# In the first two slot passes VectorE instead of ScalarE copies the turned layer-norm rows out of PSUM, and GpSimd alone makes the low halves of the exponentials

## The chip, the cores and the metric

The kernel runs on the eight cores of one Trainium2 chip, every core with the same program. Each core has its own 128 of the 1024 tokens placed first, computes what all tokens need by itself (there is no exchange between cores), and writes the 128 rows that are its own. The metric is the time of one execution in microseconds of device time, that of the slowest core. Engines are TensorE (PE in the rows, PEld its weight loads), VectorE (DVE), ScalarE (ACT), GpSimd (POOL) and SyncE (SP).

## What is computed

Two gated blocks on x (1024 x 128) with a context of 6404 x 128. The part that this change touches is the first cross-attention, a slot attention with the softmax over the slots (which are the 1024 tokens) and three passes:

```python
Pn = rmsnorm(P, input_norm_w)                  # P: the context, 6404 rows
k_proj, v_proj = Pn @ Wk.T, Pn @ Wv.T
for _ in range(3):
    sn = rmsnorm(slots, slot_norm_w)
    scores = einsum('bkd,bmd->bkm', sn @ Wq.T, k_proj) * SCALE
    attn = softmax(scores, axis=-2)            # over the slots
    attn = attn / (sum(attn, axis=-1) + EPS)
    updates = einsum('bkm,bmd->bkd', attn, v_proj)
    slots = gru_cell(updates, slots, ...)
```

After it come a feed-forward with routed experts, the second cross-attention (16 heads, over the layer norm of the same context) and a second feed-forward. The layer norm of the context, and its transpose, are made beside the three slot passes.

## The kernel before

`slot_attention` runs three passes over the context, in 51 tiles of 128 rows (`UT`). In the first two passes a tile j is worked on against all 1024 slots:

- TensorE makes its scores (`scores`, lines 658 to 660): 2 halves of 512 slots, each the sum of three products of float16 high and low parts, into one of two pairs of PSUM banks.
- VectorE takes the maximum of the tile's rows (`shift`, line 896) and turns it into the shift of the exponent (line 899).
- ScalarE makes the exponentials of 1024 columns with their sum (`exps`, line 784) into one of R = 4 buffers `e`.
- VectorE takes the reciprocal of the sum (`scaled`, line 907). ScalarE scales the context rows with it and rounds them to float16, `vh` (line 790). VectorE makes the remainder `vl` (line 916), with the rows and `vh` as inputs, both in SBUF.
- The low halves of the exponentials, `el` = `e` less its upper 16 bits, are shared: VectorE makes the first `CUT` = 192 columns (line 913, ahead of `vl`), GpSimd the other 832 (line 876). For the last two tiles the cut is at 608.
- TensorE adds the value products (`values`): three thirds of 8 products each, which read `vh` (line 668), `vl` (line 672) and `el` (line 679).

Each even tile up to 44 also carries one tile of layer-norm work in passes one and two (23 tiles a pass): ScalarE makes the high half (`ln_high`, line 776) and GpSimd a float32 copy (line 848, `ctx_ln_f`) and the low half (line 852). One step later TensorE turns both halves into the single bank 7 (`turn_ln`, lines 688 and 689); it waits for `nl_ready`, and for `nt_done`, which says that the tile before has left the bank. Four steps after its own, the turned tile is copied out of PSUM to `n_t`, 256 columns in float16 (`turned_ln`, line 771).

The order on each engine is the program's. TensorE: `values(j)`, `scores(j+3)`, and in odd steps the turn of tile j-1. VectorE: `shift(j+1)`, `scaled(j)`. ScalarE: `exps(j)`, `rows_high(j)`, then in even steps `turned_ln` of tile j-4 and `ln_high(j)`. GpSimd: `el` of j, then in even steps `ln_low(j)`. Scores of tile j wait until the exponentials of j-2 are done. The third pass serves only the core's own 128 tokens, has an order of its own, and carries the last 5 layer-norm tiles.

Of the kernel before, what the change touches and what calls it, by code (L numbers as in the profile page):

```python
# [9 lines left out]
ALU = mybir.AluOpType  # L10
# [4 lines left out]
P = 128  # L15
# [7 lines left out]
UT = -(-M // P)  # L23
# [21 lines left out]
def top(ap):  # L45

    return ap.bitcast(BF16).rearrange("p (n b) -> p b n", b=2)[:, 1, :]
# [6 lines left out]
def tile(i):  # L54
    return slice(P * i, P * i + P)
# [508 lines left out]
def slot_attention(k, scope, sq):  # L564


    nc, ps, slots = k.nc, k.ps, k.slots
    wvi = k.wvi
    whh = [k.slot_w[:, D * (6 + n):D * (7 + n)] for n in range(3)]
    qh, ql, e, el, t, slots_ready = sq.qh, sq.ql, sq.e, sq.el, sq.t, sq.slots_ready  # L570
    LEAD = 3

    CUT, LAST_CUT = 192, 608

    def cut(j):

        return CUT if j < UT - 2 else LAST_CUT

    mx, nb, sums, rec = (k.sb(f"slot_{n}", [P, R, 1], FP32, scope) for n in ("mx", "nb", "sums", "rec"))
    vh, vl = (k.sb(n, [P, R, D + 1], FP16, scope) for n in ("slot_vh", "slot_vl"))  # L580
# [8 lines left out]
    n32_ready, nh_ready, nl_ready, nt_ps, nt_done = (  # L589
        k.sem(f"cn_{n}") for n in ("n32", "nh", "nl", "nt_ps", "nt_done"))  # L590
# [14 lines left out]
    def own_only(it):  # L605
        return it == LAST

    def tiles(it):
        return range(1 if own_only(it) else TT)

    def halves(it):
        return [slice(0, TO)] if own_only(it) else [half(0), half(1)]

    def gates_before(it):
        return 2 * it

    def u_on_act(i):

        return i // 3 == 1
# [8 lines left out]
    def pair(it, j):  # L628
        return score_banks(it)[j % len(score_banks(it))]

    def ln_tile(it, j):

        return LN_TILES[it].get(j)

    def ln_bank(it):
        return 5 if own_only(it) else 7

    with nc.Block() as block:
# [117 lines left out]
        @block.scalar  # L756
        def _(act):
            for it in range(NITER):
                n0, own = it * UT, own_only(it)
                if it:  # L760
                    act.preload_act_table(ACT.Ln)
                    for h in range(2):
                        sq.square(act, it, h)
                    sq.roots(act, it, (0, 1))
                    sq.highs(act, it)

                def turned_ln(n):
                    if n is None:
                        return
                    act.wait_ge(nt_ps, n + 1)  # L770
                    act.activation(k.n_t[:, n, :, :], ps[:, ln_bank(it), 0:2 * P].rearrange("p (a n) -> p a n", a=2),
                                   ACT.Copy).then_inc(nt_done, 1)

                def ln_high(n):
                    if n is not None:
                        act.activation(k.n_rows[:, n, 0, :], k.rows[:, n, 0:D], ACT.Identity, bias=k.lnm[:, n:n + 1],
                                       scale=k.lnr[:, n:n + 1]).then_inc(nh_ready, 1)

                def exps(j):
                    b = pair(it, j)  # L780
                    act.wait_ge(nb_ready, n0 + j + 1)
                    if j >= R:
                        act.wait_ge(pv_done, n0 + j - R + 1)
                    act.activation(e[:, j % R, :].rearrange("p (h n) -> p h n", h=2), ps[:, b:b + 2, :],  # L784
                                   ACT.Exp, bias=nb[:, j % R, :], accum_out=sums[:, j % R, :]).then_inc(exp_done, 1)

                def rows_high(j):

                    act.wait_ge(rec_ready, n0 + j + 1)
                    act.activation(vh[:, j % R, :], k.rows[:, j, :], ACT.Copy, scale=rec[:, j % R, :]).then_inc(vh_ready, 1)  # L790

                if own:
                    for j in range(UT + 1):
                        if j < UT:
                            exps(j)
                        if j >= 1:
                            rows_high(j - 1)
                        turned_ln(ln_tile(it, j - 6))
                        ln_high(ln_tile(it, j))
                else:  # L800
                    for j in range(UT):
                        exps(j)
                        rows_high(j)
                        turned_ln(ln_tile(it, j - 4))
                        ln_high(ln_tile(it, j))
                act.preload_act_table(ACT.Sigmoid)
                if it == 0:
                    act.activation(k.tg[:, :], k.gates[:, :], ACT.Tanh)

                r, z, hn_r, n_t, u_t, z_not = t  # L810
                g0, width = gates_before(it), halves(it)[0].stop
                last = len(halves(it)) - 1

                def new(h, at):
                    act.wait_ge(rh_ready, g0 + h + 1)
                    act.activation(n_t[:, at], hn_r[:, at], ACT.Tanh, bias=k.cols[:, C_BIN:C_BIN + 1]).then_inc(n_ready, 1)

                if not own:
                    act.wait_ge(den_ready, it + 1)
                    for i in tiles(it):  # L820
                        if u_on_act(i):
                            act.activation(n_t[:, tile(i)], acc[i][:, 0:D], ACT.Copy, scale=den[:, 1, i:i + 1]).then_inc(u_act, 1)
                for h, at in enumerate(halves(it)):
                    act.wait_ge(ut_ps, g0 + h + 1)
                    act.activation(u_t[:, at], ps[:, GN + h, 0:width], ACT.Copy).then_inc(ut_sb, 1)
                for h, at in enumerate(halves(it)):
                    act.wait_ge(r_ps, g0 + h + 1)
                    act.activation(r[:, at], ps[:, GR + h, 0:width], ACT.Sigmoid, bias=k.bsum[:, 0:1]).then_inc(r_ready, 1)
                    if h:
                        new(h - 1, halves(it)[h - 1])  # L830

                    act.wait_ge(z_ps, g0 + h + 1)
                    act.activation(z[:, at], ps[:, GZ + h, 0:width], ACT.Sigmoid, bias=k.bsum[:, 1:2]).then_inc(z_ready, 1)
                    act.activation(z_not[:, at], ps[:, GZ + h, 0:width], ACT.Sigmoid, bias=k.zbias_neg[:, :], scale=-1.0)
                new(last, halves(it)[last])
            act.preload_act_table(ACT.Sqrt)
# [47 lines left out]
        def _(dve):  # L884
            m_chain, g_chain = Chain(dve, m_dve), Chain(dve, g_dve)
            for it in range(NITER):
# [6 lines left out]
                def shift(j):  # L893
                    q, b = j % R, pair(it, j)
                    dve.wait_ge(s_ready, n0 + j + 1)
                    m_chain(dve.tensor_reduce(mx[:, q, :], ps[:, b:b + 2, :], AX.XY, ALU.max))  # L896
                    if j >= R:
                        dve.wait_ge(exp_done, n0 + j - R + 1)
                    dve.tensor_scalar(nb[:, q, :], mx[:, q, :], -1.0, LIFT, ALU.mult, ALU.add).then_inc(nb_ready, 1)  # L899

                def scaled(j):
                    q = j % R
                    dve.wait_ge(exp_done, n0 + j + 1)
                    if j >= R:

                        dve.wait_ge(pv_done, n0 + j - R + 1)
                    dve.reciprocal(rec[:, q, :], sums[:, q, :]).then_inc(rec_ready, 1)  # L907
                    if own:
                        if j % 2:
                            dve.tensor_tensor(el[:, q, 0:TO], e[:, q, 0:TO], top(e[:, q, 0:TO]), ALU.subtract).then_inc(el_dve, 1)  # L910
                        return
                    at = slice(0, cut(j))
                    dve.tensor_tensor(el[:, q, at], e[:, q, at], top(e[:, q, at]), ALU.subtract)  # L913
                    dve.wait_ge(rec_ready, n0 + j + 1)
                    dve.wait_ge(vh_ready, n0 + j + 1)
                    dve.scalar_tensor_tensor(out=vl[:, q, :], in0=k.rows[:, j, :], scalar=rec[:, q, :],
                                             in1=vh[:, q, :], op0=ALU.mult, op1=ALU.subtract).then_inc(vl_ready, 1)

                ahead = 2 if own else 1
                for j in range(ahead):  # L920
                    shift(j)
                for j in range(UT):
                    if own:
                        scaled(j)
                    if j + ahead < UT:
                        shift(j + ahead)
                    if not own:
                        scaled(j)


                r, zh, hn_r, n_t, u_t, z_not = t
# [691 lines left out]
```

## Time and profile before

| what | value |
| --- | --- |
| time, median of 3 runs | 866.59 us (862.67 to 867.59) |
| the profiled execution, its own time | 866.42 us |
| its span on the slowest core (first to last instruction) | 864.7 us |
| spans of the eight cores | 858.4 to 864.7 us |
| TensorE busy | 817.3 us, 95% |
| VectorE, ScalarE, GpSimd busy | 598.1, 491.4, 462.8 us |
| line 876, GpSimd's share of `el` | 158.0 us in 102 instructions |
| line 913, VectorE's share of `el` | 97.8 us in 102 instructions |

The first pass runs from about 55 to 201 us of the span and the second from about 225 to 371 us. Busy time of TensorE is modelled from the starts of its products, so distances between starts tell more than lengths. The granted clock of TensorE is 9 tenths or more all through, but for one of the 40 slices, at the very start (8).

### The profile page before, as it was taken

How to read it: one execution, taken by the hardware profiler on the slowest of the kernel's cores; microseconds unless marked ns; L12 is line 12 of the kernel's file. 1: busy time of each engine (PE TensorE's matmuls, PEld its weight loads, DVE VectorE, ACT ScalarE, POOL GpSimd, SP SyncE). 2: the span in 40 equal slices, each digit the busy share in tenths (PEclk: the TensorE clock that was granted, in tenths of full speed). 3: DMA queues.
4: the chain of work that ended last, by engine and by line, in shares of the span. 5: the costliest groups of instructions: out<-in, count | busy, mean ns of one | idle time of the engine just before them, and what ended most of it. 6: DMA issues, size and time to landing. Idle time of an engine off the chain costs nothing. (4 is left out here: it accounts for less than half of the span.)

```text
span 864.7 us, 16781 instructions; the slowest of 8 cores (858.4 to 864.7 us)
## 1 busy us (share of the span) xinstructions
PE 817.3 (95%) x6145; PEld 490.6 (57%) x6165; DVE 598.1 (69%) x1295; ACT 491.4 (57%) x1012; POOL 462.8 (54%) x579
## 2 busy tenths in 40 slices
PE   3679999999999999999999989999999999999998
PEld 1556767665567667644444657655444444444458
DVE  5859999995799999849998459685566276521123
ACT  4756666666566666668998554434333433444442
POOL 3437777761477777515887006545544544555630
PEclk9899999999999999999999999999999999999999
DMA  8900000000000000000000700000000000000000
GB/s 209 281 20 2 2 1 2 2 3 1 1 2 2 2 1 2 2 1 1 2 2 1 254 39 2 1 1 2 1 1 1 1 0 1 1 1 2 0 1 4
DMA packets 11265, 18.37 MB, mean 21 GB/s; under 512 B 944, under 2 KB 10672, under 8 KB 10800
## 3 DMA queue, kind: packets, MB, share of 16 engines
q1 hardware_dynamic: 11184, 17.32, 6.7%
q8 instruction: 48, 0.79, 0.4%
q14 instruction: 33, 0.27, 0.1%
HBM read 17.25 MB, written 0.07 MB: 20 GB/s over the span
## 5 line engine op out<-in xcount | busy, mean ns | idle before, releaser
L1501 POOL TENSOR_TENSOR x_exps_lo<-x_exps 128x512 f16<-128x512 f32 (+2 forms) x204 | 171.3, 843 | 180.8 <-ACT x_exps L1485 141.3
L1485 ACT ACTIVATE x_exps<-ps 128x512 f32<-128x512 f32 (+2 forms) x255 | 130.1, 512 | 181.1 <-PE ps L1418 180.6
L876 POOL TENSOR_TENSOR slot_exps_lo<-slot_exps 128x832 f16<-128x832 f32 (+1 forms) x102 | 158.0, 1549 | 83.2 <-ACT slot_exps L784 83.2
L896 DVE TENSOR_REDUCE slot_mx<-ps 128x1 f32<-128x1024 f32 x153 | 185.9, 1215 | 14.5 <-PE ps L660 13.9
L784 ACT ACTIVATE slot_exps<-ps,slot_nb 128x1024 f32<-128x1024 f32 x153 | 168.8, 1103 | 11.8 <-DVE slot_nb L899 10.3
L1523 DVE TENSOR_REDUCE run_max<-ps 128x1 f32<-128x512 f32 (+1 forms) x208 | 130.4, 665 | 51.9 <-PE ps L1391 49.7
L790 ACT ACTIVATE slot_vh<-ctx_rows,slot_rec 128x129 f16<-128x129 f32 x153 | 61.3, 401 | 103.6 <-DVE slot_rec L907 103.6
L658 PE MATMUL ps<-slot_qh,ctx_rms_t_hi 128*128 128x512 f16 x306 | 116.2, 380 | 3.7 <-ACT slot_exps L784 3.1
L659 PE MATMUL ps<-slot_ql,ctx_rms_t_hi 128*128 128x512 f16 x306 | 116.0, 379 | 0.0
L660 PE MATMUL ps<-slot_qh,ctx_rms_t_lo 128*128 128x512 f16 x306 | 116.0, 379 | 0.0
L913 DVE TENSOR_TENSOR slot_exps_lo<-slot_exps 128x192 f16<-128x192 f32 (+1 forms) x102 | 97.8, 959 | 0.0
L1514 DVE TENSOR_TENSOR x_exps_lo<-x_exps 128x512 f16<-128x512 f32 (+1 forms) x51 | 33.3, 652 | 83.9 <-PE ps L1430 73.0
L1428 PE MATMUL ps<-x_exps,ctx_ln_rows 128*128 128x512 bf16 (+2 forms) x254 | 86.7, 342 | 1.2
L1418 PE MATMUL ps<-q_shifted_hi,ctx_ln_t 128*128 128x512 f16 (+2 forms) x255 | 85.7, 336 | 0.0
L1430 PE MATMUL ps<-x_exps_lo,ctx_ln_rows 128*128 128x512 f16 (+2 forms) x255 | 85.3, 334 | 0.3 <-POOL x_exps_lo L1501 0.2
L1417 PE MATMUL ps<-q_shifted_lo,ctx_ln_t 128*128 128x512 f16 (+2 forms) x255 | 85.5, 336 | 0.0
L1416 PE MATMUL ps<-q_shifted_hi,ctx_ln_t 128*128 128x512 f16 (+2 forms) x255 | 85.3, 335 | 0.1
L672 PE MATMUL ps<-slot_vl,slot_exps 128*128 128x129 f16 x867 | 75.1, 221 | 6.0 <-POOL slot_vl L869 1.0
L1427 PE MATMUL ps<-x_exps,ctx_ln_rows 128*128 128x512 bf16 (+2 forms) x236 | 80.1, 339 | 0.0
L668 PE MATMUL ps<-slot_vh,slot_exps 128*128 128x129 f16 x867 | 74.4, 221 | 0.1
L679 PE MATMUL ps<-slot_vh,slot_exps_lo 128*128 128x129 f16 x867 | 74.4, 221 | 0.0
L1391 PE MATMUL ps<-ctx_ln_t,q_hi 128*128 128x512 f16 (+1 forms) x208 | 69.3, 372 | 0.9 <-ACT q_hi L1464 0.5
(236 smaller groups left out, 1223.9 us busy)
## 6 DMA issues: line engine op xcount, KB each, us to landing
ffn_w<-in_ffn_w SPq DMA_DIRECT2D x1, 6144.0 KB, 21.7
ffn_w<-in_ffn_w SPq DMA_DIRECT2D x1, 4224.0 KB, 21.0
ctx_rows<-in_ctx SPq DMA_DIRECT2D x1, 1024.0 KB, 11.5
ctx_rows<-in_ctx SPq DMA_DIRECT2D x1, 896.0 KB, 10.3
ctx_rows<-in_ctx SPq DMA_DIRECT2D x1, 768.0 KB, 7.2
slot_w<-in_slot_w SPq DMA_DIRECT2D x1, 576.0 KB, 9.9
x_rows<-in_x SPq DMA_DIRECT2D x1, 512.0 KB, 7.1
ctx_rows<-in_ctx SPq DMA_DIRECT2D x1, 512.0 KB, 8.9
```

What stands on the lines that cost most here:

```text
L658: pe.matmul(o, k.pth[:, tile(j)], qh[:, half(h)], start=True, stop=False)
L659: pe.matmul(o, k.pth[:, tile(j)], ql[:, half(h)], start=False, stop=False)
L660: ins = pe.matmul(o, k.ptl[:, tile(j)], qh[:, half(h)], start=False, stop=True)
L784: act.activation(e[:, j % R, :].rearrange("p (h n) -> p h n", h=2), ps[:, b:b + 2, :], ACT.Exp, bias=nb[:, j % R, :], accum_out=sums[:, j ...
L876: pool.tensor_tensor(el[:, q, at], e[:, q, at], top(e[:, q, at]), ALU.subtract).then_inc(el_ready, 1)
L896: m_chain(dve.tensor_reduce(mx[:, q, :], ps[:, b:b + 2, :], AX.XY, ALU.max))
L913: dve.tensor_tensor(el[:, q, at], e[:, q, at], top(e[:, q, at]), ALU.subtract)
L1418: pe.matmul(o, k.n_t[:, j, 1, :], qh[:, b, w], start=False, stop=True).then_inc(s_ready, 1)
L1428: pe.matmul(o, k.n_rows[:, j, 1, :], eh, start=False, stop=False)
L1485: act.activation(e[:, u % R, 0:w], ps[:, u % NSB, 0:w], ACT.Exp).then_inc(exp_done, 1)
L1501: pool.tensor_tensor(el[:, q, 0:w], e[:, q, 0:w], top(e[:, q, 0:w]), ALU.subtract).then_inc(pool_low, 1)
L1523: dve.tensor_reduce(runmax[:, h, g:g + 1], ps[:, bank(use), 0:keys], AX.X, ALU.max).then_inc(side_free, 1)
```

## The change

In passes one and two, for all tiles but the last two, GpSimd makes all 1024 columns of `el`, and VectorE none. The copy of the turned layer-norm tile moves from ScalarE's queue, where it stood between `vh` and `ln_high`, to the end of VectorE's step, behind `vl`. What is computed stays the same. The third pass is unchanged.

```diff
-    CUT, LAST_CUT = 192, 608
+    LAST_CUT = 608
     def cut(j):
-        return CUT if j < UT - 2 else LAST_CUT
+        return 0 if j < UT - 2 else LAST_CUT
...
                     for j in range(UT):
                         exps(j)
                         rows_high(j)
-                        turned_ln(ln_tile(it, j - 4))
                         ln_high(ln_tile(it, j))
...
-                    at = slice(0, cut(j))
-                    dve.tensor_tensor(el[:, q, at], e[:, q, at], top(e[:, q, at]), ALU.subtract)
+                    if cut(j):
+                        at = slice(0, cut(j))
+                        dve.tensor_tensor(el[:, q, at], e[:, q, at], top(e[:, q, at]), ALU.subtract)
                     dve.wait_ge(rec_ready, n0 + j + 1)
                     dve.wait_ge(vh_ready, n0 + j + 1)
                     dve.scalar_tensor_tensor(out=vl[:, q, :], ...).then_inc(vl_ready, 1)
+
+                def turned_ln(n):
+                    if n is None:
+                        return
+                    dve.wait_ge(nt_ps, n + 1)
+                    dve.tensor_scalar(k.n_t[:, n, :, :], ps[:, ln_bank(it), 0:2 * P].rearrange("p (a n) -> p a n", a=2),
+                                      1.0, None, ALU.mult).then_inc(nt_done, 1)
...
                     if not own:
                         scaled(j)
+                        turned_ln(ln_tile(it, j - 4))
```

VectorE's queue in the first pass, one step of before (`slot_mx` the maximum, `slot_nb` the shift, `slot_rec` the reciprocal, `slot_exps_lo` is `el`, `slot_vl` is `vl`; `sm_vh` says that `vh` is ready):

```order
L896 TENSOR_REDUCE slot_mx<-ps 128x1 [waits sm_s]
L899 TENSOR_SCALAR slot_nb<-slot_mx 128x1 [waits sm_exp,sm_dve]
L907 RECIPROCAL slot_rec<-slot_sums 128x1 [waits sm_pv,sm_exp]
L913 TENSOR_TENSOR slot_exps_lo<-slot_exps 128x192
L916 SCALAR_TENSOR_TENSOR slot_vl<-ctx_rows,slot_rec,slot_vh 128x129 [waits sm_vh,sm_rec]
```

The same queue after the change, an even step and the odd step behind it (`ctx_ln_t` is `n_t`; the same instructions have other line numbers):

```order
L898 TENSOR_SCALAR slot_nb<-slot_mx 128x1 [waits sm_exp,sm_dve]
L906 RECIPROCAL slot_rec<-slot_sums 128x1 [waits sm_pv,sm_exp]
L916 SCALAR_TENSOR_TENSOR slot_vl<-ctx_rows,slot_rec,slot_vh 128x129 [waits sm_vh,sm_rec]
L923 TENSOR_SCALAR ctx_ln_t<-ps 128x256 [waits cn_nt_ps]
L895 TENSOR_REDUCE slot_mx<-ps 128x1 [waits sm_s]
L898 TENSOR_SCALAR slot_nb<-slot_mx 128x1 [waits sm_exp,sm_dve]
L906 RECIPROCAL slot_rec<-slot_sums 128x1 [waits sm_pv,sm_exp]
L916 SCALAR_TENSOR_TENSOR slot_vl<-ctx_rows,slot_rec,slot_vh 128x129 [waits sm_vh,sm_rec]
```

The 192 columns ahead of every `vl` are gone, and behind the `vl` of an even step stands the copy, ahead of the next reduction.

ScalarE's queue at the same place of the first pass, before (`slot_vh` is `vh`, `ctx_ln_rows` the high half of the layer norm):

```order
L784 ACTIVATE slot_exps,slot_sums<-ps,slot_nb 128x1024 [waits sm_pv,sm_nb]
L790 ACTIVATE slot_vh<-ctx_rows,slot_rec 128x129 [waits sm_rec]
L771 ACTIVATE ctx_ln_t<-ps 128x256 [waits cn_nt_ps]
L776 ACTIVATE ctx_ln_rows<-ctx_rows,ctx_ln_m,ctx_ln_r 128x128
L784 ACTIVATE slot_exps,slot_sums<-ps,slot_nb 128x1024 [waits sm_pv,sm_nb]
```

And after the change:

```order
L784 ACTIVATE slot_exps,slot_sums<-ps,slot_nb 128x1024
L790 ACTIVATE slot_vh<-ctx_rows,slot_rec 128x129
L776 ACTIVATE ctx_ln_rows<-ctx_rows,ctx_ln_m,ctx_ln_r 128x128
L784 ACTIVATE slot_exps,slot_sums<-ps,slot_nb 128x1024
L790 ACTIVATE slot_vh<-ctx_rows,slot_rec 128x129
```

The copy has left, and the high half of the layer norm follows `vh` at once.

TensorE's queue at the turn, which the change leaves as it is (`cn_nt_done` counts the copies, `cn_nl` the low halves of the layer norm):

```order
L660 MATMUL ps<-slot_qh,ctx_rms_t_lo 128x512
L688 MATMUL ps<-ident_h,ctx_ln_rows 128x128 [waits cn_nt_done,cn_nl]
L689 MATMUL ps<-ident_h,ctx_ln_rows 128x128
L668 MATMUL ps<-slot_vh,slot_exps 128x129 [waits sm_vh]
L668 MATMUL ps<-slot_vh,slot_exps 128x129 x7
L672 MATMUL ps<-slot_vl,slot_exps 128x129 [waits sm_vl]
```

The turn stands between the scores of tile j+3 and the values of tile j+1, so all that follows it waits with it; after the change `cn_nt_done` is raised by VectorE's queue and no longer by ScalarE's.

## Rows read from the trace of the kernel before

**Rows 1.** Busy us by engine in one stretch: start:end length, busy (instructions), clock, DMA

```profile
90.00:190.00 100.00, 98.08 (x1089) 69.46 (x1087) 90.57 (x176) 63.60 (x140) 71.47 (x69) 1.00 0.01 2
```

**Rows 2.** Who waited for line 916, over the whole run: us in total, times

```profile
  PEld ps L672: 12.9, 45
```

**Rows 3.** Timeline, TensorE: start us, length, engine, line, operation, out<-in [idle before]

```profile
120.64 0.62 PE L668 MATMUL ps<-slot_vh,slot_exps 128*128 128x129 f16 x8
...
122.00 0.38 PE L658 MATMUL ps<-slot_qh,ctx_rms_t_hi 128*128 128x512 f16 x1
...
123.30 0.62 PE L668 MATMUL ps<-slot_vh,slot_exps 128*128 128x129 f16 x8
...
124.03 0.63 PE L672 MATMUL ps<-slot_vl,slot_exps 128*128 128x129 f16 x8
...
126.21 0.10 PEld L688 LDWEIGHTS ps<-ident_h,ctx_ln_rows 128*128 128x128 f16 x1 [0.29 <-issue]
126.25 0.22 PE L688 MATMUL ps<-ident_h,ctx_ln_rows 128*128 128x128 f16 x1
...
126.36 0.62 PE L668 MATMUL ps<-slot_vh,slot_exps 128*128 128x129 f16 x8
```

**Rows 4.** Timeline of the same stretch, VectorE

```profile
120.73 1.23 DVE L896 TENSOR_REDUCE slot_mx<-ps 128x1 f32<-128x1024 f32 x1 [0.17 <-PE ps L660]
...
122.15 1.56 DVE L913 TENSOR_TENSOR slot_exps_lo<-slot_exps 128x192 f16<-128x192 f32 x1
...
123.63 0.34 DVE L916 SCALAR_TENSOR_TENSOR slot_vl<-ctx_rows,slot_rec,slot_vh 128x129 f16<-128x129 f32 x1
...
123.90 1.21 DVE L896 TENSOR_REDUCE slot_mx<-ps 128x1 f32<-128x1024 f32 x1
...
125.93 0.36 DVE L916 SCALAR_TENSOR_TENSOR slot_vl<-ctx_rows,slot_rec,slot_vh 128x129 f16<-128x129 f32 x1 [0.29 <-ACT slot_vh L790]
...
126.45 1.23 DVE L896 TENSOR_REDUCE slot_mx<-ps 128x1 f32<-128x1024 f32 x1 [0.17 <-PE ps L660]
```

**Rows 5.** Timeline of the same stretch, GpSimd and ScalarE

```profile
121.92 1.57 POOL L876 TENSOR_TENSOR slot_exps_lo<-slot_exps 128x832 f16<-128x832 f32 x1 [0.60 <-ACT slot_exps L784]
...
123.84 1.57 POOL L876 TENSOR_TENSOR slot_exps_lo<-slot_exps 128x832 f16<-128x832 f32 x1 [0.34 <-ACT slot_exps L784]
...
125.40 0.56 POOL L848 TENSOR_SCALAR ctx_ln_f<-ctx_rows,ctx_ln_r,ctx_ln_m 128x128 f32<-128x128 f32 x1
125.42 0.41 ACT L790 ACTIVATE slot_vh<-ctx_rows,slot_rec 128x129 f16<-128x129 f32 x1 [1.66 <-DVE slot_rec L907]
...
125.73 0.36 ACT L771 ACTIVATE ctx_ln_t<-ps 128x256 f16<-128x256 f32 x1
...
125.99 0.48 ACT L776 ACTIVATE ctx_ln_rows<-ctx_rows,ctx_ln_m,ctx_ln_r 128x128 f16<-128x128 f32 x1
...
126.38 1.10 ACT L784 ACTIVATE slot_exps<-ps,slot_nb 128x1024 f32<-128x1024 f32 x1
...
127.65 1.57 POOL L876 TENSOR_TENSOR slot_exps_lo<-slot_exps 128x832 f16<-128x832 f32 x1 [0.59 <-ACT slot_exps L784]
```

**Rows 6.** Timeline at the start of the first pass

```profile
56.53 1.80 POOL L876 TENSOR_TENSOR slot_exps_lo<-slot_exps 128x832 f16<-128x832 f32 x1 [14.79 <-ACT slot_exps L784]
...
57.20 1.28 DVE L916 SCALAR_TENSOR_TENSOR slot_vl<-ctx_rows,slot_rec,slot_vh 128x129 f16<-128x129 f32 x1 [0.30 <-ACT slot_vh L790]
```

**Rows 7.** Single lines over the whole run: duration ns min/median/max, first and last start

```profile
L876 POOL TENSOR_TENSOR slot_exps_lo<-slot_exps x102: 879/1574/1803, 56.5 to 367.5; 128x832 f16<-128x832 f32 x98, 128x416 f16<-128x416 f32 x4
L913 DVE TENSOR_TENSOR slot_exps_lo<-slot_exps x102: 336/953/1752, 56.6 to 367.6; 128x192 f16<-128x192 f32 x98, 128x608 f16<-128x608 f32 x4
L848 POOL TENSOR_SCALAR ctx_ln_f<-ctx_rows,ctx_ln_r,ctx_ln_m x51: 444/565/691, 58.3 to 447.3; 128x128 f32<-128x128 f32 x51
L943 DVE TENSOR_SCALAR slot_exps<-ps,slot_den x11: 342/343/351, 203.0 to 475.0; 128x128 f32<-128x128 f32 x11
L380 DVE SCALAR_TENSOR_TENSOR ctx_rms_t_lo<-ps,ctx_rms_t_hi x13: 545/678/691, 26.2 to 48.6; 128x512 f16<-128x512 f32 x12, 128x384 f16<-128x384 f32 x1
```

## The prediction, made before the changed kernel ran

> **What bounds the kernel now.** I read the table of busy time by stretch first: in a stretch of the first pass TensorE is busy 98.08 of 100 us at a granted clock of 1.00, VectorE 90.57, GpSimd 71.47, ScalarE 63.60 [rows 1]. So in the passes only what lets TensorE wait counts. The list of who waits for what shows one wait of weight: 45 times the second third of the value products (line 672) waits for `vl`, the low half of the scaled rows (line 916), 12.9 us in all [rows 2]. The timeline of one pair of steps shows where it comes from.
>
> I call the tiles of that stretch B (odd), C (even), D (odd) and E (even). Only even tiles carry layer-norm work, so the pattern repeats every two steps. From the reduction of C at 120.73 to that of E at 126.45 a pair takes 5.72 us [rows 4]. TensorE's own work in it [rows 3]: values of one tile 120.64 to 122.00, 1.36; scores of one tile 122.00 to 123.30, 1.30; the turn of one layer-norm tile 126.25 to 126.36, 0.11. Two, two and one make 5.43; values of B have a gap (line 672 starts 0.73 after line 668, where it is 0.46 when nothing is missing: 0.27), and 5.72 - 0.27 = 5.45.
>
> Why `vl` of B is late: GpSimd starts its 832 columns at 121.92 and needs 1.57 us [rows 5]. VectorE starts its 192 columns at 122.15 and needs 1.56 us [rows 4], until 123.71, though the shortest such instruction takes 0.336 [rows 7]. It stands still until GpSimd is through (123.49) and ends 0.22 behind it. Only then comes `vl`, 123.63 to 123.97, and TensorE goes on at 124.03.
>
> **Part 1, GpSimd makes the low halves alone.** Two forms of line 876 give the price of a column: 1.574 for 832 (the median), 0.879 for 416 (the shortest) [rows 7], so 1.67 ns, and 1024 columns take 1.574 + 192 x 0.00167 = 1.89 us, 0.32 more. VectorE loses its 0.34 us. But `vl` itself reads two tensors from SBUF, and is it held too? The start of the first pass answers: GpSimd 56.53 to 58.33, `vl` starts at 57.20 and takes 1.28 us instead of 0.34, ending 0.15 behind GpSimd [rows 6]. So `vl` now waits for GpSimd directly.
>
> **Part 2, ScalarE loses its copy (line 771).** Between 125.73 and 125.99 [rows 5] it takes 0.26 us of ScalarE's path from `vh` of C to the exponentials of D, so those start 0.26 sooner, and GpSimd's part with them (it starts 1.27 behind the exponentials: 126.38 to 127.65). The chain from the reduction of D through exponentials, GpSimd and `vl` to the next odd reduction was 5.72 and becomes: 2.48 (123.90 to 126.38) - 0.26 + 1.27 + 1.89 + 0.15 - 0.07 (the next VectorE instruction starts 0.07 before `vl` ends: 123.97 to 123.90) = 5.46. That is TensorE's own 5.45, so the stall at line 672 goes: -12.9 us. GpSimd's longer instruction is hidden as long as a pair is over 5.46; its own work in a pair, 2 x 1.89 + 0.44 + 0.43, fits.
>
> **Part 3, VectorE gets the copy, behind `vl`.** What is late next is the turn. TensorE turns tile n at line 688 only after `nt_done` says that tile n-1 has left the single bank (7). ScalarE's copy was 125.73 to 126.09, and the weights of the turn loaded at 126.21, the product at 126.25, just as the scores of E ended [rows 3, 5]. It was on time with nothing to spare. The new copy comes after `vl` of C. In a frame where the stall at B is gone, values of B run from 123.30 to 124.66, scores of E to 125.96, and the turn is wanted at 125.96. The reduction of D can start 0.20 behind the scores (126.25 to 126.45 shows that distance), at 123.50 and not at 123.90: all that follows it on VectorE and ScalarE moves up by 0.40. `vh` of C starts at 125.02, and `vl` of C at 125.53 (it was 125.42 and 125.93). The copy follows 0.27 later, at 125.80.
>
> The trace has no copy of 256 columns out of PSUM on VectorE. Bounds: line 380 takes 0.545 for 384 columns and 0.678 for 512, 0.133 per 128, which gives 0.41 for 256; line 943 takes 0.343 for 128, which gives 0.476 [rows 7]. I take the middle, 0.44. From its end to the turn: 0.06 as from `vl` to line 672 (123.97 to 124.03), or 0.16 as from ScalarE's copy to line 688 (126.09 to 126.25); I take 0.11. So the turn starts at 125.80 + 0.44 + 0.11 = 126.35 and TensorE waits 0.39.
>
> Then the port. GpSimd's part of C starts 3.11 behind the reduction of C (120.73 to 123.84). With pairs of about 5.9 us the reduction of C stands at 120.36 in this frame, so that part ends at 120.36 + 3.11 + 1.89 = 125.36, and `ctx_ln_f` (line 848) follows it at once. `vl` of C at 125.53 comes during it. Does an instruction with one tensor input hold `vl` too? Line 848 takes 0.444 at its shortest, and 0.565 in the median, where VectorE's 192 columns start just ahead of it [rows 5, 7]: the two do keep each other out. I take that it works the other way round as well: line 848 ends at 125.80, `vl` 0.15 later at 125.95 instead of 125.87, and the wait becomes 0.47.
>
> The Trainium skill has this as a rule (SBUF — State Buffer, "Who interferes with whom"): a VectorE instruction with two SBUF inputs contends with a GpSimd instruction that reads SBUF, and one with a single SBUF input does not. [Rows 6] agree for the long instruction, with 1.28 us; for line 848 ahead of `vl` no row of before shows it. By that rule the sum is that of the forecast, without it that of the rival without the port.
>
> **The sum.** A turn with such a wait comes 22 times in each of two passes (tiles n = 1 to 22 of a pass; the first finds its bank free): 44 x 0.47 = +20.7. The stall at line 672: -12.9. The first `vl` of a pass ends some 0.1 later, since GpSimd's first instruction goes from 1.80 to 1.89: +0.2. Together +8.0 us. The pair goes from 5.72 to 5.92. The third pass keeps its copies on ScalarE, and the stages behind are not touched: 0. The profiled run took 866.42 us (its span 864.7), the median of the runs is 866.59; 866.4 + 8.0 = 874.4.
>
> VectorE gets no fuller by this (0.34 twice out, 0.44 once in): it is the place of the copy in its queue that costs. Behind the copy waits the reduction of E, which needs the scores at 125.96 + 0.20 = 126.16 and finds VectorE free at about 126.25; that 0.1 is hidden, since TensorE's own turn is later still.
>
> **Rivals.** *No hold by line 848:* the wait is 0.39, 44 x 0.39 = 17.2, the sum +4.5: 870.9. For it: no row shows `vl` held by an instruction with one input.
>
> *The copy is in time, and the change is faster:* the 12.9 us stay gained and nothing is added, 866.4 - 12.9 + 0.2 = 853.7. The point from which it decides is the end of the copy at about 125.85 in the frame above; I have it at 126.3. For it: VectorE has slack elsewhere, and were TensorE not stopped for another reason, pairs of 5.46 are what all other chains allow. Against it: two instructions, `vl` and the copy, stand behind `vh`, where ScalarE had the copy directly behind `vh`.
>
> *The hold is dearer:* line 848 is itself stretched to its 0.565, `vl` of C ends at 126.07, and the wait is 0.59: 44 x 0.59 = 26.0, sum +13.3, 879.7. For it: its median in these passes; against it: what stretched it was line 913, which is gone.
>
> *It does no more than trade one wait for the other:* at the cheapest ends, 0.41 for the copy and 0.06 to the turn, without a hold, the wait is 0.31, 13.6 us against 12.9: 867.3. The change does do what it says: the order of instructions has the copy and lacks the 192 columns.
>
> **Chances.** Forecast 0.50; no hold 0.22; dearer 0.10; faster 0.12; a mere trade 0.06. About 0.5%, 4.3 us, is what a measurement of this kernel can tell from no change. The forecast and the dearer case lie beyond it, the case without a hold on its edge (870.9 against 870.9): slower 0.68, same 0.19, faster 0.13. The range from the mere trade to behind the dearer case, 867 to 882, leaves out the faster case and little above. At the dear ends of copy (0.476) and reaction (0.16) the forecast gives 44 x 0.56 - 12.7 = +11.9, 878.3, inside it.
>
> **What would show it.** In the profile of the changed kernel: the 45 waits at line 672 for `vl` are gone or under 2 us (part 1 and 2); GpSimd's low halves take 1.89 us; the copies take 0.41 to 0.48 us and stand in VectorE's timeline behind `vl` of the even tile; line 688 or its weights wait 44 times for VectorE's copy, some 20 us (part 3); pairs are 5.92 us, and `vl` of even tiles takes a little over 0.36 us (the hold). I am wrong if the pairs are under 5.7 us, if the turn doesn't wait, or if line 672 still does.

## The result, and the profile after

The changed kernel takes 873.05 us in the median of its six executions, against 866.74 us of the kernel before beside it. Some executions are longer because some of their cores show a lower granted clock; the medians count them, the ratios leave them out, and where too few others remained (e1, e2, e4, e8 and the first run of e3; beside the first runs of e1 to e4 the kernel before has none under 883 us) the fastest time is given as such and the length of the passes decides. The ratio is 1.0063, with a 95% interval of 1.0041 to 1.0085: 0.0063 x 866.74 = 5.5 us slower. Measured once more beside the experiments below (e7), it is 1.0088 (1.0068 to 1.0109). The forecast was 874.4 us, 8.0 us slower, with a range of 867 to 882.

The profiled execution took 869.32 us (span 867.6 us). The spans hold a start of varying length, so I compare the passes themselves, by the first and the last reduction of the first pass. Timeline of VectorE, kernel before (columns as in [rows 4]):

```profile
53.79 1.23 DVE L896 TENSOR_REDUCE slot_mx<-ps 128x1 f32<-128x1024 f32 x1 [4.70 <-PE ps L660]
...
194.85 1.21 DVE L896 TENSOR_REDUCE slot_mx<-ps 128x1 f32<-128x1024 f32 x1
```

And the kernel after:

```profile
49.46 1.22 DVE L895 TENSOR_REDUCE slot_mx<-ps 128x1 f32<-128x1024 f32 x1 [3.10 <-PE ps L660]
...
193.97 1.23 DVE L895 TENSOR_REDUCE slot_mx<-ps 128x1 f32<-128x1024 f32 x1
```

That is 141.06 us before and 144.51 us after. The second pass gives 140.98 and 144.51. So the two passes cost 3.45 + 3.53 = 7.0 us; this is where the time went.

Busy time in the stretch of [rows 1], after the change:

```profile
90.00:190.00 100.00, 95.44 (x1061) 67.40 (x1059) 73.79 (x153) 57.33 (x120) 79.02 (x67) 1.00 0.01 2
```

TensorE is down from 98.08 to 95.44 us, VectorE from 90.57 to 73.79, ScalarE from 63.60 to 57.33; GpSimd is up from 71.47 to 79.02. VectorE got emptier and the kernel slower.

The timeline of one pair of steps, first TensorE, as in [rows 3]:

```profile
122.38 0.38 PE L658 MATMUL ps<-slot_qh,ctx_rms_t_hi 128*128 128x512 f16 x1
...
123.45 0.38 PE L660 MATMUL ps<-slot_qh,ctx_rms_t_lo 128*128 128x512 f16 x1
...
124.05 0.10 PEld L688 LDWEIGHTS ps<-ident_h,ctx_ln_rows 128*128 128x128 f16 x1 [0.72 <-issue]
124.08 0.22 PE L688 MATMUL ps<-ident_h,ctx_ln_rows 128*128 128x128 f16 x1 [0.25 <-DVE ctx_ln_t L923]
...
124.19 0.61 PE L668 MATMUL ps<-slot_vh,slot_exps 128*128 128x129 f16 x8
```

VectorE, as in [rows 4] (line 895 is the reduction, line 923 the copy):

```profile
121.20 1.23 DVE L895 TENSOR_REDUCE slot_mx<-ps 128x1 f32<-128x1024 f32 x1 [0.31 <-PE ps L660]
...
123.25 0.36 DVE L916 SCALAR_TENSOR_TENSOR slot_vl<-ctx_rows,slot_rec,slot_vh 128x129 f16<-128x129 f32 x1 [0.54 <-ACT slot_vh L790]
...
123.53 0.41 DVE L923 TENSOR_SCALAR ctx_ln_t<-ps 128x256 f16<-128x256 f32 x1
...
123.87 1.23 DVE L895 TENSOR_REDUCE slot_mx<-ps 128x1 f32<-128x1024 f32 x1
...
125.91 0.83 DVE L916 SCALAR_TENSOR_TENSOR slot_vl<-ctx_rows,slot_rec,slot_vh 128x129 f16<-128x129 f32 x1 [0.54 <-ACT slot_vh L790]
...
127.05 1.22 DVE L895 TENSOR_REDUCE slot_mx<-ps 128x1 f32<-128x1024 f32 x1 [0.31 <-PE ps L660]
```

GpSimd and ScalarE, as in [rows 5] (line 847 is `ctx_ln_f`):

```profile
121.14 1.89 POOL L875 TENSOR_TENSOR slot_exps_lo<-slot_exps 128x1024 f16<-128x1024 f32 x1 [0.39 <-ACT slot_exps L784]
...
122.74 0.41 ACT L790 ACTIVATE slot_vh<-ctx_rows,slot_rec 128x129 f16<-128x129 f32 x1 [1.68 <-DVE slot_rec L906]
...
123.02 0.45 POOL L847 TENSOR_SCALAR ctx_ln_f<-ctx_rows,ctx_ln_r,ctx_ln_m 128x128 f32<-128x128 f32 x1
...
123.05 0.48 ACT L776 ACTIVATE ctx_ln_rows<-ctx_rows,ctx_ln_m,ctx_ln_r 128x128 f16<-128x128 f32 x1
...
124.69 1.90 POOL L875 TENSOR_TENSOR slot_exps_lo<-slot_exps 128x1024 f16<-128x1024 f32 x1 [0.59 <-ACT slot_exps L784]
```

From one odd reduction to the next a pair takes 5.85 us (121.20 to 127.05) in place of 5.72. The last scores of the even tile start at 123.45 and are through 0.21 later, by the distance of such starts. The turn could start at 123.66 and starts at 124.08: TensorE stands still for 0.42 us. The copy that it waits for runs from 123.53 to 123.94, and the turn starts 0.14 behind its end. `vl` of the odd tile (125.91) takes 0.83 us, held by GpSimd, and no one waits for it: line 672 has lost its waits, as two views of single lines say (first line 916 and who waited for it, then the copy and who waited for it):

```profile
L916 DVE SCALAR_TENSOR_TENSOR slot_vl<-ctx_rows,slot_rec,slot_vh x102: 342/385/1385, 52.9 to 371.7; 128x129 f16<-128x129 f32 x102
...
  PEld ps L672: 1.1, 4
  PE ps L672: 0.4, 2
```

```profile
L923 DVE TENSOR_SCALAR ctx_ln_t<-ps x46: 408/411/419, 64.8 to 366.8; 128x256 f16<-128x256 f32 x46
...
  PE ps L688: 11.1, 41
```

The 12.9 us in 45 waits of [rows 2] are 1.5 us in 6. The copy has 41 waits instead. Their 11.1 us are not the whole price: the view counts TensorE as busy until the modelled end of the product before, 0.17 us longer than the distance of starts (0.38 against 0.21), so a wait of 0.42 shows as 0.25. By the distances of starts 44 turns wait, as forecast, 19 us in all.

GpSimd's low halves and the float32 layer-norm copy:

```profile
L875 POOL TENSOR_TENSOR slot_exps_lo<-slot_exps x102: 880/1894/1896, 52.2 to 370.2; 128x1024 f16<-128x1024 f32 x98, 128x416 f16<-128x416 f32 x4
```

```profile
L847 POOL TENSOR_SCALAR ctx_ln_f<-ctx_rows,ctx_ln_r,ctx_ln_m x51: 444/450/565, 54.1 to 449.7; 128x128 f32<-128x128 f32 x51
```

1024 columns take 1.89 us, as worked out. Line 847 is back at 0.45 from 0.565 [rows 7] with VectorE's 192 columns gone; in e1 below, without them too, its median is 0.448, in e2, with them, 0.588, and in e3, where `vl` starts ahead of it, 0.591.

### The profile page after: what moved, and what is told of

Its sections match the earlier page's. It is cut to its first block and busy times, and to the rows that moved or that the text cites. A ratio compares the mean times of both kernels' runs of the same rounds, so it can differ in the third digit from the quotient of the medians.

```text
span 867.6 us, 16683 instructions; the slowest of 8 cores (865.8 to 867.6 us)
## 1 busy us (share of the span) xinstructions
PE 815.6 (94%) x6145; PEld 487.3 (56%) x6165; DVE 556.3 (64%) x1243; ACT 478.6 (55%) x966; POOL 488.6 (56%) x579
## 5 line engine op out<-in xcount | busy, mean ns | idle before, releaser
L875 POOL TENSOR_TENSOR slot_exps_lo<-slot_exps 128x1024 f16<-128x1024 f32 (+1 forms) x102 | 189.1, 1854 | 79.0 <-ACT slot_exps L784 79.0
L916 DVE SCALAR_TENSOR_TENSOR slot_vl<-ctx_rows,slot_rec,slot_vh 128x129 f16<-128x129 f32 x102 | 59.6, 584 | 53.8 <-ACT slot_vh L790 53.8
```

What stands on the lines that cost most here:

```text
L875: pool.tensor_tensor(el[:, q, at], e[:, q, at], top(e[:, q, at]), ALU.subtract).then_inc(el_ready, 1)
```

## The experiments

The theory: the change gains 0.26 us on ScalarE's path and loses more at the turn, which waits for the single bank 7 until VectorE, behind `vl`, has emptied it. The rivals: GpSimd's longer instruction is what costs; or VectorE's queue, whose reduction comes late behind the copy; and for one term of the sum, whether a GpSimd instruction with one input holds `vl`. Lengths of a pass are read as above, from its first to its last reduction.

| kernel | first, second pass (us) | usual pair (us) | time |
| --- | --- | --- | --- |
| before | 141.06, 140.98 | 5.72 | 866.74 |
| whole change | 144.51, 144.51 | 5.84 | 1.0063 of before |
| e1: GpSimd alone | 140.92, 141.29 | 5.71 to 5.72 | fastest 866.6 |
| e2: copy alone | 144.62, 144.06 | 5.84 to 5.85 | fastest 871.2 |
| e3: copy ahead of `vl` | 135.28, 135.60 | 5.44 to 5.45 | 0.9867 of before |
| e4: turn later | 135.30, 135.63 | 5.44 to 5.46 | fastest 854.8 |
| e5: e3 with the 192 columns | 136.52, 136.45 | 5.46 and 5.54 in turn | 0.9904 of before |
| e6: one-input instruction added | 152.92, 153.10 | 6.15 to 6.16 | 890.2 (one execution) |
| e8: copy made twice | 151.71, 151.69 | 6.17 | 906.2; cores at full clock: spans 878.9 to 883.2 |
| e9: two-input instruction added | 162.25, 162.03 | 6.61 to 6.62 | 906.5 (one execution) |

**e1, GpSimd alone.** Only the cut goes; ScalarE keeps its copy.

```diff
-        return CUT if j < UT - 2 else LAST_CUT
+        return 0 if j < UT - 2 else LAST_CUT
```

> Part one of the change alone: GpSimd makes all 1024 columns, ScalarE keeps its copy. My theory (the cost of the change is TensorE's wait for VectorE's copy): the turn does not wait for VectorE, the chain reduction of D, exponentials, GpSimd, vl, next odd reduction is 2.48 + 1.27 + 1.89 + 0.15 - 0.07 = 5.72 us a pair, as before, and line 672 still waits some 0.27 us a pair: 866.7 us, within 1 of before. Rival (GpSimd's longer instruction is what costs): 5 to 6 us slower than before, as the whole change.

Passes of 140.92 and 141.29 us, as before, and the waits at line 672 unchanged (who waited for whom: us, times, longest):

```profile
PEld ps L672 <- DVE slot_vl L917: 12.8, 46, 0.4
```

By itself this half of the change does nothing. The sum of five terms in the expectation gave 5.72, the traces give 5.71 and 5.72. The rival is refuted. A repetition:

> GpSimd alone, ScalarE keeps its copy, once more for its time: pairs of 5.72 us, 865 to 868 us, 0.998 to 1.003 of the kernel before.

Its fastest execution took 866.58 us, that of before beside it 866.35.

**e2, the copy alone.** VectorE has the copy behind `vl` and keeps its 192 columns.

```diff
-    LAST_CUT = 608
+    CUT, LAST_CUT = 192, 608
...
-        return 0 if j < UT - 2 else LAST_CUT
+        return CUT if j < UT - 2 else LAST_CUT
```

> Part two alone: VectorE makes the copy behind vl and keeps its 192 columns of the low halves; GpSimd 832. My theory: the turn waits 0.41 us a pair as with the whole change, pairs of 5.84 us, 872 us, 5 to 6 slower than before. Rival (GpSimd's longer instruction is what costs): the 0.26 us off ScalarE's path come through, 855 to 862 us.

144.62 and 144.06 us: (144.62 + 144.06) - (141.06 + 140.98) = 6.6 us over before, nearly the whole 7.0. Its fastest execution took 871.18 us. The timeline shows the same row of events:

```profile
119.97 0.35 DVE L916 SCALAR_TENSOR_TENSOR slot_vl<-ctx_rows,slot_rec,slot_vh 128x129 f16<-128x129 f32 x1 [0.29 <-ACT slot_vh L790]
...
120.18 0.38 PE L660 MATMUL ps<-slot_qh,ctx_rms_t_lo 128*128 128x512 f16 x1
120.24 0.42 DVE L923 TENSOR_SCALAR ctx_ln_t<-ps 128x256 f16<-128x256 f32 x1
...
120.80 0.22 PE L688 MATMUL ps<-ident_h,ctx_ln_rows 128*128 128x128 f16 x1 [0.25 <-DVE ctx_ln_t L923]
```

`vl` at 119.97, the copy behind it until 120.66, the turn at 120.80, 0.14 behind its end; the last scores were through at 120.39.

**e3, the copy ahead of `vl`.** VectorE waits 0.54 us for `vh` in each step; the copy goes there.

```diff
+                    turned_ln(ln_tile(it, j - 4))
                     dve.wait_ge(rec_ready, n0 + j + 1)
                     dve.wait_ge(vh_ready, n0 + j + 1)
                     dve.scalar_tensor_tensor(out=vl[:, q, :], ...
...
                         scaled(j)
-                        turned_ln(ln_tile(it, j - 4))
```

> The whole change with VectorE's copy moved ahead of vl, into the 0.54 us in which VectorE waits for vh. My theory: the copy ends at about 0.45 us after the reciprocal's start plus 0.08, some 0.6 us sooner, the turn does not wait, line 672 does not either, pairs of 5.46 us: 44 x 0.38 = 17 us less than the whole change, 855 to 857 us. Rival (VectorE is too full for the copy wherever it stands, or the GpSimd hold costs): over 865.

> The copy ahead of vl with GpSimd alone, once more for its time, since only few runs of the first call were undisturbed: 855 to 857 us, 0.986 to 0.989 of the kernel before.

The fastest execution of the first run took 855.25 us; the second run gives 0.9867 of before, interval 0.9845 to 0.9889. The timeline (VectorE's reciprocal, copy and `vl`, then the turn twice):

```profile
120.46 0.16 DVE L913 RECIPROCAL slot_rec<-slot_sums 128x1 f32<-128x1 f32 x1
120.54 0.41 DVE L904 TENSOR_SCALAR ctx_ln_t<-ps 128x256 f16<-128x256 f32 x1
...
121.17 0.39 DVE L924 SCALAR_TENSOR_TENSOR slot_vl<-ctx_rows,slot_rec,slot_vh 128x129 f16<-128x129 f32 x1 [0.22 <-ACT slot_vh L790]
...
121.50 0.22 PE L688 MATMUL ps<-ident_h,ctx_ln_rows 128*128 128x128 f16 x1
...
126.94 0.22 PE L688 MATMUL ps<-ident_h,ctx_ln_rows 128*128 128x128 f16 x1
```

The copy ends at 120.95, 0.55 ahead of the turn; `vl` starts at 121.17, having waited only the 0.22 us that were left. Pairs are 5.44 us (121.50 to 126.94), TensorE's own 5.45. The same instructions on the same engines: only the order of two of them differs from the whole change, and 18 us lie between them (289.02 - 270.88 in the passes; 0.9867 against 1.0088 in the time, on one chip). VectorE was not too full for the copy.

**e4, the turn later.** VectorE stays as in the whole change; TensorE turns a tile behind the values of the next one.

```diff
                         values(j)
+                        turn_ln(ln_tile(it, j - 2))
                         if j + LEAD < UT:
                             scores(j + LEAD)
-                        turn_ln(ln_tile(it, j - 1))
```

> The whole change with TensorE's turn placed behind the values of the next tile, 1.36 us later in its queue; VectorE, ScalarE and GpSimd as in the whole change. My theory: the copy is done by then, nothing waits for it, pairs of 5.46 to 5.5 us, 855 to 858 us. Rival (the time sits in VectorE's queue, whose reduction comes late behind the copy): the pairs stay over 5.7 us, 866 or more.

> The turn one half step later, once more for its time: pairs of 5.45 us, 853 to 856 us, 0.985 to 0.989 of the kernel before, as the copy ahead of vl.

135.30 and 135.63 us, as e3; the first run's passes are 135.34 and 135.66 us, its executions 874.9 to 877.7 us. Busy time in the stretch of [rows 1], second run:

```profile
90.00:190.00 100.00, 100.00 (x1143) 74.01 (x1142) 78.36 (x168) 61.27 (x128) 84.73 (x71) 1.00 0.01 2
```

TensorE is busy 100.00 of 100 us. This takes the wait away without touching VectorE's queue, so it is the wait and not a late reduction that cost the time. The fastest execution of the second run took 854.82 us.

**e5, e3 with the 192 columns kept.** The cut as in e2, the copy as in e3.

> The copy on VectorE ahead of vl, and VectorE keeps its 192 columns (only part two of the change, in the better place). My theory (the copy off ScalarE's path is the gain, its place is the loss, the split of the low halves is worth nothing): the chain is 2.22 + 1.27 + 1.57 + 0.41 = 5.47 us, pairs of 5.46 us, 855 to 857 us. Rival (GpSimd alone is needed for the gain, since the 192 columns still stand between GpSimd's hold and vl, and now the copy too): pairs of 5.6 us or more, 861 or more.

0.9904 of before (0.9889 to 0.992). Nearly all of the gain, but not all: pairs are 5.50 us in the mean, not 5.46, and both passes together 2.1 us longer than those of e3.

```profile
90.00:190.00 100.00, 100.00 (x1125) 71.67 (x1124) 97.91 (x202) 61.28 (x127) 73.62 (x71) 1.00 0.01 2
```

VectorE is at 97.91 of 100 us here, against 80.95 in the same stretch of e3: it has the copy and the 192 columns, and part of the latter is standing behind GpSimd. That brings a part of the turn's wait back:

```profile
122.64 0.68 DVE L920 TENSOR_TENSOR slot_exps_lo<-slot_exps 128x192 f16<-128x192 f32 x1
...
123.25 0.41 DVE L904 TENSOR_SCALAR ctx_ln_t<-ps 128x256 f16<-128x256 f32 x1
...
123.47 0.38 PE L660 MATMUL ps<-slot_qh,ctx_rms_t_lo 128*128 128x512 f16 x1
...
123.80 0.22 PE L688 MATMUL ps<-ident_h,ctx_ln_rows 128*128 128x128 f16 x1
```

The 192 columns take 0.68 us in place of 0.34, the copy behind them ends at 123.66, and the turn starts 0.14 later, at 123.80, though the last scores were through at 123.68. So GpSimd's half of the change is worth 2 us, once the copy stands in the better place.

**e8, the copy made twice.** The dose of the suspected wait is doubled in one part.

```diff
                     dve.wait_ge(nt_ps, n + 1)
+                    dve.tensor_scalar(n_twice[:, :, :], ps[:, ln_bank(it), 0:2 * P].rearrange(...), 1.0, None, ALU.mult)
                     dve.tensor_scalar(k.n_t[:, n, :, :], ...
```

> The whole change, with VectorE's copy made twice in a row, the first one into a tile that nobody reads (added work). My theory (the distance from vl to the end of the copy is what TensorE waits for): the second copy starts 0.34 us after the first, line 688 waits 0.75 instead of 0.41, pairs of 6.18 us, 872 + 44 x 0.34 = 887 us. Rival (some other wait stands behind the turn): under 880.

```profile
124.12 0.36 DVE L917 SCALAR_TENSOR_TENSOR slot_vl<-ctx_rows,slot_rec,slot_vh 128x129 f16<-128x129 f32 x1 [0.54 <-ACT slot_vh L791]
...
124.39 0.41 DVE L924 TENSOR_SCALAR n_twice<-ps 128x256 f16<-128x256 f32 x1
...
124.73 0.41 DVE L926 TENSOR_SCALAR ctx_ln_t<-ps 128x256 f16<-128x256 f32 x1
...
125.29 0.22 PE L689 MATMUL ps<-ident_h,ctx_ln_rows 128*128 128x128 f16 x1 [0.58 <-DVE ctx_ln_t L926]
```

The second copy starts 0.34 behind the first, and pairs go from 5.84 to 6.17, by 0.33. TensorE stands still for 0.58 + 0.17 = 0.75 us, as forecast. What is added ahead of the copy's end comes out at TensorE whole. Both passes together are (151.71 + 151.69) - 289.02 = 14.4 us longer than in the whole change, 44 x 0.33.

**e6 and e9, does GpSimd hold `vl`?** One more GpSimd instruction of 128x512, its result unused, where `vl` of the even tile starts: with one input in e6, with two in e9.

```diff
+                    if not own:
+                        pool.tensor_scalar(junk, k.x[:, 0:4, :], 1.0, None, ALU.mult)
                     pool.tensor_scalar(n32[:, :], k.rows[:, n, 0:D], ...
```

and in e9 in place of the added line

```diff
+                        pool.tensor_tensor(junk, k.x[:, 0:4, :], k.x[:, 4:8, :], ALU.subtract)
```

> The whole change, and in each even step of passes one and two GpSimd makes one more instruction ahead of the float32 layer-norm copy: a scaling of 128x512 float32 with one tensor input, some 0.8 us long, its result not used (added work, nothing left out). It stands where vl of the even tile starts. Theory of the hold (one input is enough to hold vl): vl of even tiles takes 0.7 to 0.8 us and ends 0.14 to 0.15 behind that instruction, the turn waits 0.3 to 0.4 longer, pairs of 6.2 us, 885 to 890 us. Rival (only two inputs hold): vl of even tiles stays at 0.34 to 0.36 us, pairs of 5.84 us, 872 us.

```profile
119.64 1.48 POOL L849 TENSOR_SCALAR junk<-x_rows 128x512 f32<-128x512 f32 x1
...
119.86 0.53 DVE L919 SCALAR_TENSOR_TENSOR slot_vl<-ctx_rows,slot_rec,slot_vh 128x129 f16<-128x129 f32 x1 [0.54 <-ACT slot_vh L791]
```

`vl` starts 0.22 us into an instruction of 1.48 us and takes 0.53 us: it ends at 120.39, 0.73 before GpSimd does. Both expectations missed: neither 0.75 nor 0.36. Where `vl` starts sooner after GpSimd, it takes longer:

```profile
338.27 1.49 POOL L849 TENSOR_SCALAR junk<-x_rows 128x512 f32<-128x512 f32 x1
338.33 0.70 DVE L919 SCALAR_TENSOR_TENSOR slot_vl<-ctx_rows,slot_rec,slot_vh 128x129 f16<-128x129 f32 x1 [0.54 <-ACT slot_vh L791]
```

It ends 0.76 behind GpSimd's start here and 0.75 behind it above. So `vl` is held, but only until some 0.6 us of the 1.48 have passed. Why the hold ends so early is not shown. The layer-norm copy, which also has one input, holds `vl` to its end. e1 shows it (line 848 is the copy, line 917 is `vl`):

```profile
163.62 0.45 POOL L848 TENSOR_SCALAR ctx_ln_f<-ctx_rows,ctx_ln_r,ctx_ln_m 128x128 f32<-128x128 f32 x1
163.81 0.39 DVE L917 SCALAR_TENSOR_TENSOR slot_vl<-ctx_rows,slot_rec,slot_vh 128x129 f16<-128x129 f32 x1 [0.54 <-ACT slot_vh L790]
...
333.63 0.45 POOL L848 TENSOR_SCALAR ctx_ln_f<-ctx_rows,ctx_ln_r,ctx_ln_m 128x128 f32<-128x128 f32 x1
333.74 0.48 DVE L917 SCALAR_TENSOR_TENSOR slot_vl<-ctx_rows,slot_rec,slot_vh 128x129 f16<-128x129 f32 x1 [0.54 <-ACT slot_vh L790]
```

`vl` starts 0.19 and 0.11 behind line 848's start, takes 0.39 and 0.48 us, and ends 0.13 and 0.14 behind its end. So do all 38 in e1 that start during line 848, by 0.14 to 0.15. It is otherwise in four places of the kernel before where line 848 is itself stretched to 0.66 to 0.69 us: `vl`, 0.15 to 0.18 in, still takes 0.35 to 0.36. The pairs of 6.15 us, near the 6.2 of the theory, are no witness for a hold, since GpSimd's own work in a pair is now 2 x 1.89 + 1.48 + 0.44 + 0.43 = 6.13 us; it became the bound.

> As the run with the one-input instruction, but the added GpSimd instruction is a subtraction of 128x512 with two tensor inputs (added work), 0.400 + 384 x 0.00167 = 1.04 us long. Theory (two inputs hold vl to their end, one input does not): vl of even tiles takes 0.95 to 1.0 us and ends 0.15 behind it, pairs of 6.4 us, some 898 us. Rival (both kinds delay vl alike, by some 0.2 us): vl takes 0.5 us, pairs of 6.05 to 6.1 us, 883 us.

```profile
123.23 1.27 POOL L849 TENSOR_TENSOR junk<-x_rows 128x512 f32<-128x512 f32 x1
...
123.52 1.13 DVE L919 SCALAR_TENSOR_TENSOR slot_vl<-ctx_rows,slot_rec,slot_vh 128x129 f16<-128x129 f32 x1 [0.54 <-ACT slot_vh L791]
...
125.13 0.22 PE L689 MATMUL ps<-ident_h,ctx_ln_rows 128*128 128x128 f16 x1 [1.02 <-DVE ctx_ln_t L926]
```

Here `vl` takes 1.13 us and ends at 124.65, 0.15 behind GpSimd's 124.50: with two inputs the instruction of 512 columns holds it to the end. Both the theory's 0.95 to 1.0 us and the rival's 0.5 missed. The added instruction took 1.27 us, not the 1.04 worked out, and the pair grows by what `vl` grows: 5.84 + (1.13 - 0.36) = 6.61, as measured.

**e7, the whole change on the chip of e3 and e5.**

> The whole change itself, on the same chip as the runs beside it: 1.004 to 1.009 of the kernel before, pairs of 5.84 us.

1.0088 (1.0068 to 1.0109), passes of 144.48 and 144.50 us.

## Why the prediction came out as it did

*GpSimd alone.* 1.89 us for 1024 columns: right to the digit. `vl` held directly by it, to 0.15 behind its end: right (125.91 + 0.83 = 126.74; GpSimd's instruction ran from 124.69 to 126.59). That the longer instruction is hidden: shown by e1.

*The copy off ScalarE's path.* That the chain gets 0.26 shorter and line 672 stops waiting: right, 12.9 us became 1.5. e3 and e4 show what it is worth once nothing else is in the way: passes 5.4 to 5.8 us shorter than before.

*The turn waits for VectorE.* Right in kind, and shown from four sides: it is there with the copy alone (e2), gone when the copy is earlier (e3), gone when the turn is later (e4), and grows one for one with the copy (e8). Its size was forecast as 0.47 and is 0.42. The terms: the copy 0.44, measured 0.411; from its end to the turn 0.11, measured 0.14; and the hold of `vl` by line 848, 0.08, measured 0.02.

*The hold is the term that was mis-sized.* That line 848 holds `vl` was a guess, turned round from line 848's own 0.565 us, and it was right: in e1 `vl` takes 0.39 and 0.48 us and ends 0.13 and 0.14 behind line 848. Wrong was when. The forecast had line 848 start 0.17 ahead of `vl` (125.36 and 125.53); after the change it starts 0.23 ahead (123.02 and 123.25) and is through that much sooner, so `vl` takes 0.36 where 0.342 is its shortest: 0.02, not 0.08. By itself the 0.36 would not tell a hold from none; the rows of e1 do. The prediction could have read it too: in three places of the trace of before `vl` takes 0.43 to 0.47 us and ends 0.14 behind line 848. e6 shows the limit of the guess: a one-input instruction of 512 columns holds `vl` for 0.6 of its 1.48 us only. The Trainium skill (SBUF — State Buffer, "Who interferes with whom") has a VectorE instruction with two SBUF inputs contend with any GpSimd instruction that reads SBUF. Line 848 in e1 agrees with it by 0.48 us, e9 by 1.13. The same section of the Trainium skill calls the shared ports an exclusive lock; e6, where `vl` ended 0.73 before GpSimd did, shows that this one did not last for the whole instruction, and there the measurement decides.

*The sum.* With the measured terms: 44 x 0.42 = 18.5, less 12.9 - 1.5 = 11.4, plus 0.2 for the first pairs (6.12 and 6.06 become 6.20), gives +7.3; the passes show +7.0, the first comparison of times +5.5 and the second +7.6 (0.0088 x 864.7). Two things are not in it and nearly cancel. A wait of 0.42 makes a pair longer by 5.84 - 5.44 (e3) = 0.40 only, which is 0.9 less over 44. Against that stands what was not forecast: one pair in each pass takes 6.19 us, 0.35 more than its neighbours, 0.7 in all (in e1, e3 and e4 one pass is longer than the other by about as much). In both, VectorE pauses for about 0.36 us when what the rows show it waiting for is done, in the first pass ahead of `vl`, which starts 0.45 behind the end of `vh` (99.43 and 99.88) in place of 0.10, in the second ahead of the reciprocal; what it does there no row shows. So the forecast of +8.0 was 2.2 too high for the wait (44 x 0.05), 1.5 too low for line 672, which kept 6 waits, and came within 1.0 in part by luck.

*The rivals.* The faster case named its point rightly, the end of the copy: e3 brings it forward and gives 0.9867 of before, 851.6 to 855.3 us, where the rival had 853.7. The case without a hold (870.9), the mere trade (867.3) and the dearer hold (879.7) did not come about; of these only the first is near in time, and what sets it aside are the rows of e1 and not the time.

## What to carry to other kernels

When an instruction moves to an emptier engine, look first at where it lands in that engine's queue and who waits for its end, and only then at how full the engine is: here the same copy behind `vl` costs 0.6 to 0.9% and ahead of it gains 1.3%. A buffer with a single slot (bank 7) turns the end of its consumer into a gate on the producer; list that wait for every move of a consumer. And look for a place where the new engine stands waiting anyway, as VectorE did for 0.54 us ahead of `vl`.

## What was not expected of the hardware

`vl`, a VectorE instruction with two SBUF inputs, waits for a running GpSimd instruction with two inputs until 0.15 us behind its end (0.83, 1.13 and 1.28 us for a `vl` of 0.34). With one input it differed: GpSimd's 128x128 held it to 0.13 and 0.14 us behind its end (0.48 us), its 128x512 of 1.48 us only until 0.75 us behind its start (0.53 and 0.70 us). A 128x512 float32 scaling took GpSimd 1.48 us, more than the 1.27 us of a subtraction with two inputs of the same size; I had worked out 0.8 and 1.04.
